# Row-tiled products, the last tile's input transposes moved behind tile 2, and layer 2 in plain fp32 in two parts

## The chip, the cores and the metric

One core of a Trainium2 chip. TensorE (PE) multiplies and transposes into PSUM, VectorE (DVE) and ScalarE (ACT) do elementwise work and copies, GpSimd (POOL) issues the gathers, SyncE (SP) issues the other transfers. Each engine runs its own list of instructions; semaphores tie them together. The metric is the device time in microseconds of one execution, the median of the runs.

## The reference

39 embedding rows of 16 numbers are looked up for each of 512 samples. Two interaction layers follow, then a three-layer MLP, all in fp32:

```python
e = stack([tbl_f[ids[:, f]] for f in range(39)], axis=1)     # 512 x 39 x 16
X0 = Xi = e
for W in (W0, W1):                       # (39*39) x 128, (39*128) x 128
    z = einsum('bmd,bnd->bdmn', X0, Xi).reshape(512, 16, -1)
    Xi = einsum('bdp,po->bod', z, W)
    res.append(Xi)
z = sum(concatenate(res, axis=1), axis=-1)                   # 512 x 256
h = concatenate([z, dense_ctx], axis=1)                      # + 16
h = maximum(h @ W_top1 + b_top1, 0)                          # 512
h = maximum(h @ W_top2 + b_top2, 0)                          # 256
y = h @ W_top3                                               # 512 x 1
```

## The kernel before, in words

The batch is cut into 4 tiles of 128 samples, a tile into 4 chunks of 32 samples (512 columns of sample and dimension).

**Gathers.** GpSimd issues one indirect DMA for each tile and field, in the order of the fields (L313). Of tiles 0 and 1 the 19 fields with small tables are picked by one-hot matmuls instead (`pick`, L678), so there are 20 + 20 + 39 + 39 = 118 gathers. ScalarE copies the first 30 fields three times and more into `emb_wrap` (`wrap`), VectorE the last nine, the late ones (`wrap_late`, L346).

**Transposes of the inputs.** TensorE transposes `emb_wrap` in four quarters (`inputs_t`, L620), ScalarE copies them to `periodic` (L519). SP then makes shifted copies of `periodic` by DMA in `left` and `pairs` (`replicas`), 9 transfers a chunk.

**Layer 1.** VectorE multiplies `pairs` with `left` (`products`, L361), seven products for a chunk, and TensorE multiplies them with the summed W0 (`layer1`, L632).

**What layer 2 takes.** For the sum over d, layer 2 needs G[n, m, b], the sum over d of X1[b, n, d] X0[b, m, d]. `chunk_t` (L645, L649) transposes X1 and X0 of a chunk so that (sample, d) lies on partitions. VectorE spreads X0 out into a block diagonal (`diagonal`, L371), and `g_products` (L662) multiplies: four groups of 8 samples, each a matmul with K = 128 and 320 columns (39 fields and a column of ones, times 8 samples). The last gives the sum of X1. The groups write four PSUM banks, the same banks as the input transposes. ScalarE copies each bank to `g_sb` (`g_copy`, L540), and the next products of a bank wait for that.

**Order on TensorE in a tile t:** layer 1 of chunks 0 and 1, chunk_t 0, layer 1 of chunk 2, chunk_t 1, g_products 0, the input transposes of tile t + 1, layer 1 of chunk 3, chunk_t 2, g_products 1, chunk_t 3, g_products 2 and 3. That is written out by hand, as is the order on each other engine; tiles 1 and 2 are one hardware loop. Nothing reorders it.

**Layer 2 and MLP.** W1 is loaded over `pairs` when tile 3 has used it. The first 13 fields are plain fp32 matmuls (L731 to L737). For 26 fields ScalarE and VectorE split weights and data in two fp32r parts, and three matmuls replace one (L742 to L744). Then come the MLP's layers in three fp32r matmuls each (L753 to L764), the last layer in fp32 and the store of the output.

Of the kernel before, what the change touches and what calls it, by code (L numbers as in the profile page):

```python
# [27 lines left out]
TILE = 128  # L28
# [10 lines left out]
GROUPS = CB // GB  # L39
QUARTERS = 4  # L40
# [19 lines left out]
L2_WHOLE = 13  # L60
L2_SPLIT = FIELDS - L2_WHOLE
W1_FIRST = KT * COLS // CIN
H1T, H2T = H1 // 128, H2 // 128


def dlrm_tower(nc, tables, ids, small_ids, small_tables, row_ids, ctx_t, w0_pq, w0_qp, w1, wt1, bt1, wt2, bt2, wt3,
# [5 lines left out]
    with ctx:  # L72
# [19 lines left out]
        emb = sb("emb", [TILE, TILES, FIELDS, DIM])  # L92
# [7 lines left out]
        room = sb("room", [128, 3 * COLS])  # L100
        x1 = sb("x1", [CIN, 2, CB, DIM])
        x1_t = sb("x1_t", [128, 2, GROUPS, CIN])
        x0_diag = sb("x0_diag", [128, 2, GROUPS, FIELDS + 1, GB])
        w0_sb = sb("w0_sb", [ROWS, KT, CIN])
        more_room = sb("more_room", [128, 3 * CIN])
# [9 lines left out]
        y_sb = flat[0:1, 0:BATCH]  # L115
        ident = sb("ident", [128, 128])
        diag = sb("diag", [128, GB])

        spare = pairs[:, :, :, :].rearrange("p c k n -> p (c k n)")
        w1_sb = spare[:, 0:FIELDS * CIN].rearrange("p (m o) -> p m o", m=FIELDS)  # L120


        g_high = sb_over("g_high", pairs_at + 4 * 2 * KT * COLS, [CIN, L2_SPLIT, BATCH], fp32r)
        g_low = sb_over("g_low", g_at, [CIN, FIELDS + 1, BATCH], fp32r)
        w1_high = sb_over("w1_high", periodic_at, [CIN, L2_SPLIT, CIN], fp32r)
        w1_low = sb_over("w1_low", pairs_at, [CIN, FIELDS, CIN], fp32r)
        wt1_at = FIELDS * CIN
# [56 lines left out]
        ps_l2, ps_h1, ps_h2, ps_y = ps_x1t, [ps_x1[0], ps_x1[1], ps_x0t, ps_in[0]], ps_in[1:3], ps_in[3]  # L184
# [15 lines left out]
        s_gathered, s_gathered_late = sem("s_gathered"), sem("s_gathered_late")  # L200
# [17 lines left out]
        s_g = sems("s_g", GROUPS)  # L218
        s_g_sb = sems("s_g_sb", GROUPS)
        s_w1_high, s_w1_low, s_g_high, s_g_low = sem("s_w1_high"), sem("s_w1_low"), sem("s_g_high"), sem("s_g_low")  # L220
        s_l2_whole = sem("s_l2_whole")
# [27 lines left out]
        def _(sp):  # L249
# [14 lines left out]
            sp.dma_start(w0_stage[:, half:2 * half], w0_qp).then_inc(s_w0, 16)  # L264

            def replicas(t, first):

                transposed = 1 if first else sp.to_reg(t + 1)
                used = None if first else sp.to_reg(t)
                read = [None if first else sp.to_reg(CHUNKS * (t - 1) + c + 1) for c in range(CHUNKS)]  # L270
                for c in range(CHUNKS):
                    if c == 0:
                        for q in range(QUARTERS):
                            sp.wait_ge(s_periodic[q], transposed)
                    if not first:
                        sp.wait_ge(s_xt, read[c])
# [4 lines left out]
                    if not first:  # L281
                        sp.wait_ge(s_l1[c], used)
                    elif c == 2:
                        sp.wait_ge(s_picked[3], 1)
# [6 lines left out]
            with sp.Fori(1, TILES) as t:  # L291
                replicas(t, False)
            w1_src = w1.rearrange("(m n) o -> n m o", n=CIN)
            sp.wait_ge(s_l1[0], TILES)
            sp.dma_start(w1_sb[:, 0:W1_FIRST, :], w1_src[:, 0:W1_FIRST, :]).then_inc(s_w1, 16)
            sp.wait_ge(s_l1[1], TILES)
            sp.dma_start(w1_sb[:, W1_FIRST:, :], w1_src[:, W1_FIRST:, :]).then_inc(s_w1, 16)
# [10 lines left out]
        def _(pool):  # L308
            pool.wait_ge(s_ids, 16)

            for t in range(TILES):
                for f in range(gathered_from(t), FIELDS):
                    pool.indirect_dma_start(  # L313
                        out=emb[:, t, f, :], out_offset=None, in_=tables[f],
                        in_offset=bass.IndirectOffsetOnAxis(ap=ids_sb[:, t, f:f + 1], axis=0),
                    ).then_inc(s_rows[t] if f < LATE else s_late_rows[t], 16)
# [3 lines left out]
                    if t >= 1 and f == LATE + 3:  # L320
                        pool.wait_ge(s_rows[t], 16 * (LATE - gathered_from(t)))
                        pool.sem_inc(s_gathered, 1)
# [492 lines left out]
```

## Time and profile before

| | |
|---|---|
| Median of 3 runs | 270.2 us (267.86 to 273.05) |
| The profiled execution | 271.76 us, its span 270.0 us |
| TensorE busy | 223.8 us (83%) |
| VectorE busy | 156.1 us (58%) |
| ScalarE busy | 99.6 us (37%) |
| GpSimd busy | 128.8 us (48%) |
| Granted clock of TensorE, mean | 0.937 |
| Moved by DMA | 35.25 MB |

The span goes from the first to the last instruction of the profiled execution. Busy shares are averages over stages that differ; the page also cuts the span into 40 slices of 6.75 us, and the timeline gives each instruction. An fp32 matmul shows as two matmul instructions with a weight load each (PEld), an fp32r matmul as one. A matmul's end in the timeline is modelled, so the pace of a series is read from one start to the next form's start.

### The profile page before, as it was taken

How to read it: one execution, taken by the hardware profiler on the slowest of the kernel's cores; microseconds unless marked ns; L12 is line 12 of the kernel's file. 1: busy time of each engine (PE TensorE's matmuls, PEld its weight loads, DVE VectorE, ACT ScalarE, POOL GpSimd, SP SyncE). 2: the span in 40 equal slices, each digit the busy share in tenths (PEclk: the TensorE clock that was granted, in tenths of full speed). 3: DMA queues.
4: the chain of work that ended last, by engine and by line, in shares of the span. 5: the costliest groups of instructions: out<-in, count | busy, mean ns of one | idle time of the engine just before them, and what ended most of it. 6: DMA issues, size and time to landing. Idle time of an engine off the chain costs nothing.

```text
span 270.0 us, 3174 instructions
## 1 busy us (share of the span) xinstructions
PE 223.8 (83%) x1046; PEld 135.3 (50%) x1046; DVE 156.1 (58%) x230; ACT 99.6 (37%) x171; POOL 128.8 (48%) x122
## 2 busy tenths in 40 slices
PE   0019377989998999959999940899999999999996
PEld 0018165354665644454744430656445565488872
DVE  0799297657725856721965720239768141999270
ACT  1353150004454504431720150527011269992032
POOL 4788778777877777877777776000000000000000
PEclk9999755799999999989999996699999999999999
DMA  6960005767516676503776600056677940000000
GB/s 165 396 183 7 6 8 153 217 212 224 175 23 196 205 189 206 168 9 101 215 225 212 218 13 7 0 158 216 214 220 237 291 149 1 0 2 0 0 0 0
DMA packets 23571, 35.25 MB, mean 131 GB/s; under 512 B 5211, under 2 KB 9147, under 8 KB 23302
## 3 DMA queue, kind: packets, MB, share of 16 engines
q1 hardware_dynamic: 19782, 34.11, 40.6%
q0 software_dynamic: 3776, 0.97, 3.6%
q8 instruction: 7, 0.11, 0.2%
q14 instruction: 6, 0.05, 0.1%
HBM read 9.51 MB, written 0.00 MB: 35 GB/s over the span
## 4 chain that ended last, share of the span: by engine, by line
POOL 46%; PE 35%; issue 14%; DMA 3%; DVE 1%; ACT 0%; DVEq 0%; POOLq 0%
POOL emb L313 46%; PE bank L632 11%; PE bank L662 6%; PE bank L737 4%; PE bank L744 2%; PE bank L743 2%; PE bank L742 2%; DMA emb<-tbl,ids_sb 2%; PE bank L620 1%; PE bank L645 1%; DMA ids_sb<-ids 1%; PE bank L649 1%; PE bank L762 1%; PE bank L769 1%; PE bank L764 1%
## 5 line engine op out<-in xcount | busy, mean ns | idle before, releaser
L313 POOL DMA_INDIRECT emb<-tbl,ids_sb x118 | 128.6, 1090 | 38.5 <-issue 35.4
L632 PE MATMUL bank<-pairs,w_sb 117*128 117x512 f32 (+1 forms) x224 | 102.8, 614 | 2.7 <-DVE pairs L361 2.0
L361 DVE TENSOR_TENSOR pairs<-pairs,left 117x512 f32<-117x512 f32 x96 | 64.2, 688 | 29.0 <-DMA pairs<-periodic 28.0
L632 PEld LDWEIGHTS bank<-pairs,w_sb 117*128 117x128 f32 (+1 forms) x224 | 43.5, 198 | 53.5 <-issue 48.7
L526 ACT COPY x<-bank 128x512 f32<-128x512 f32 x16 | 9.3, 584 | 89.7 <-PE bank L632 89.7
L662 PE MATMUL bank<-x_diag,x_t 128*128 128x320 f32 x128 | 37.7, 442 | 0.0
L620 PE MATMUL bank<-ident,emb_wrap 128*123 128x128 f32 x64 | 14.7, 408 | 19.8 <-DVE emb_wrap L346 14.5
L540 ACT COPY g_sb<-bank 128x320 f32<-128x320 f32 (+1 forms) x64 | 26.9, 427 | 7.6 <-PE bank L662 1.6
L371 DVE TENSOR_TENSOR x_diag<-bank,diag 128x1248 f32<-128x1248 f32 x16 | 23.2, 1451 | 9.8 <-PE bank L649 9.8
L662 PEld LDWEIGHTS bank<-x_diag,x_t 128*128 128x128 f32 x128 | 23.4, 190 | 8.8
L361 DVE TENSOR_TENSOR pairs<-periodic,left 117x512 f32<-117x512 f32 x16 | 11.0, 688 | 25.9 <-DMA left<-periodic 25.5
L620 PEld LDWEIGHTS bank<-ident,emb_wrap 128*123 128x123 f32 x64 | 13.9, 308 | 21.7 <-DVE emb_wrap L346 15.5
L678 PE MATMUL bank<-g_sb,pairs 128*128 128x48 bf16 x248 | 8.1, 194 | 19.5 <-DVE g_sb L396 19.5
L519 ACT COPY periodic<-bank 123x512 f32<-123x512 f32 x16 | 14.4, 1051 | 20.9 <-PE bank L620 19.8
L678 PEld LDWEIGHTS bank<-g_sb,pairs 128*128 128x128 bf16 x248 | 7.8, 103 | 20.8 <-issue 20.8
L473 DVE TENSOR_TENSOR g_low<-g_sb,g_high 128x512 fp32r<-128x512 f32 x26 | 15.7, 684 | 0.0
L593 ACT CAST g_high<-g_sb 128x512 fp32r<-128x512 f32 x26 | 13.6, 619 | 0.0
L385 DVE TENSOR_SCALAR pairs<-g_sb,row_of 128x1024 bf16<-128x1024 f16 (+1 forms) x28 | 13.1, 538 | 0.0
L645 PEld LDWEIGHTS bank<-ident,x 128*128 128x128 f32 x64 | 7.8, 140 | 8.6 <-issue 8.1
L534 ACT COPY x_t<-bank 128x512 f32<-128x512 f32 x16 | 9.4, 585 | 5.0 <-PE bank L649 4.6
L742 PE MATMUL bank<-g_high,w_low 128*128 128x512 f32 x26 | 10.5, 406 | 0.0
L737 PE MATMUL bank<-g_sb,pairs 128*128 128x512 f32 x24 | 10.5, 593 | 0.0
(62 smaller groups left out, 166.3 us busy)
## 6 DMA issues: line engine op xcount, KB each, us to landing
pairs<-periodic SPq DMA_DIRECT2D x80, 234.0 KB
left<-periodic SPq DMA_DIRECT2D x48, 78.0 KB
pairs<-periodic SPq DMA_DIRECT2D x16, 156.0 KB
emb<-tbl,ids_sb POOLq DMA_INDIRECT x118, 3.2
g_sb<-small_ids SPq DMA_DIRECT2D x1, 1216.0 KB, 6.7
pairs<-small_ids SPq DMA_DIRECT2D x1, 1216.0 KB, 12.6
pairs<-wt SPq DMA_DIRECT2D x2, 512.0 KB, 6.2
g_sb<-small_tables SPq DMA_DIRECT2D x1, 704.0 KB, 8.3
```

The lines of the kernel that those rows point to most:

```text
L313: pool.indirect_dma_start(out=emb[:, t, f, :], out_offset=None, in_=tables[f], in_offset=bass.IndirectOffsetOnAxis(ap=ids_sb[:, t, f:f + 1 ...
L361: nc.vector.tensor_tensor(z, b, a, ALU.mult).then_inc(s_z[c], 1)
L371: nc.vector.tensor_tensor(x0_diag[:, c % 2, :, 0:FIELDS, :], src[:, :, :, None].broadcast_to([128, GROUPS, FIELDS, GB]), diag[:, None, Non ...
L473: nc.vector.tensor_tensor(g_low[:, m, :], g_sb[:, m, :], g_high[:, i, :].bitcast(fp32), ALU.subtract).then_inc(s_g_low, 1)
L519: nc.scalar.copy(dst, src).then_inc(s_periodic[q], 1)
L540: nc.scalar.copy(g_sb[:, :, bass.ds(col, GB)], ps_g[g][:, 0:(FIELDS + 1) * GB].rearrange("p (m b) -> p m b", b=GB)).then_inc(s_g_sb[g], 1)
L620: last = nc.tensor.transpose(ps_in[q][0:PERIODIC, i * TILE:(i + 1) * TILE], emb_wrap[:, :, 4 * q + i], ident[:, :])
L632: last = nc.tensor.matmul(ps_x1[s][:, :], w0_sb[0:rows, k, :], pairs[0:rows, c, k, :], start=k == 0, stop=k == KT - 1)
L662: nc.tensor.matmul(ps_g[g][:, 0:(FIELDS + 1) * GB], x1_t[:, c % 2, g, :], x0_diag[:, c % 2, g, :, :].rearrange("p m b -> p (m b)"), start= ...
L678: last = nc.tensor.matmul(ps_picked[q][:, at:at + PARTS * DIM], one_hot[t][v][:, r, i, :], table_row.rearrange("p n d -> p (n d)"), start= ...
L737: last = nc.tensor.matmul(ps_l2[:, :], w1_sb[:, m, :], g_sb[:, m, :], start=False, stop=False)
L742: nc.tensor.matmul(ps_l2[:, :], w1_low[:, m, :], g_high[:, i, :], start=False, stop=False)
```

## The change

- `g_products` runs in row tiles. The partitions are cut in 4 row tiles of 32 (2 samples and 16 dimensions). Each group gives 4 matmuls with K = 32 and 80 columns, one for each row tile and into that row tile's bank; the bank's semaphore comes with the fourth group. The block diagonal has 2 columns instead of 8 for each field, and `ids` are put in another order on the host so that the outputs keep their place.
- The last tile's input transposes, its copies into `emb_wrap` and to `periodic` come after tile 2's last products instead of amid tile 2.
- Layer 2 is plain fp32 for all 39 fields. It runs once for the first 384 rows behind tile 2 (14 fields ahead of tile 3's transposes, 25 behind them), and once for the last 128 rows at the end. The sums' high and low parts are made once for each part. The splits of W1 and G are gone.
- W1 has its own place and is loaded at the start of the kernel, behind W0.
- `emb` keeps two tiles instead of four. GpSimd waits for the copies out of tile t - 2 before it gathers tile t, and signals nothing itself; ScalarE and VectorE wait for the gathered rows.
- The loops over tiles 1 and 2 are written out.

```diff
@@ vector
             def wrap_late(t):
-                dve.wait_ge(s_gathered_late, t)
+                dve.wait_ge(s_late_rows[t], 16 * (FIELDS - LATE))
...
@@ gpsimd
             for t in range(TILES):
+                if t >= 2:
+                    pool.wait_ge(s_wrap, WRAPS * (t - 1))
                 for f in range(gathered_from(t), FIELDS):
...
-                    if t >= 2 and f == 3:
-                        pool.wait_ge(s_late_rows[t - 1], 16 * (FIELDS - LATE))
-                        pool.sem_inc(s_gathered_late, 1)
...
@@ sync
             sp.dma_start(w0_stage[:, half:2 * half], w0_qp).then_inc(s_w0, 16)
+            sp.dma_start(w1_sb[:, :, :], w1.rearrange("(m n) o -> n m o", n=CIN)).then_inc(s_w1, 16)
...
@@ scalar
+            def sum_highs(cols, part):
+                act.wait_ge(s_l2, part + 1)
+                for n, src in enumerate((sum1[:, cols], ps_l2[part][:, 0:cols.stop - cols.start])):
+                    nc.scalar.copy(sum_high[n][:, cols], src).then_inc(s_sum_high, 1)
...
@@ tensor
-            def g_products(t, c, first, last=False):
+            def g_products(t, c, first, beside=False):
                 n = CHUNKS * t + c
                 pe.wait_ge(s_x1_t, n + 1)
                 pe.wait_ge(s_diag, n + 1)
                 for g in range(GROUPS):
-                    if not first or c >= 1:
-                        pe.wait_ge(s_g_sb[g], n)
-                    pe.wait_ge(s_periodic[g], t + 1 if c == 0 or last else t + 2)
-                    nc.tensor.matmul(ps_g[g][:, 0:(FIELDS + 1) * GB], x1_t[:, c % 2, g, :],
-                                     x0_diag[:, c % 2, g, :, :].rearrange("p m b -> p (m b)"),
-                                     start=True, stop=True).then_inc(s_g[g], 1)
+                    for r in range(ROW_TILES):
+                        if g == 0:
+                            if not first or c >= 1:
+                                pe.wait_ge(s_g_sb[r], n)
+                            pe.wait_ge(s_periodic[r], t + 2 if c > 0 and beside else t + 1)
+                        rows = slice(r * RT, (r + 1) * RT)
+                        out = ps_g[r][:, 0:(FIELDS + 1) * GB].rearrange("p (m b) -> p m b", b=GB)
+                        mm = nc.tensor.matmul(out[:, :, g * RB:(g + 1) * RB], x1_t[rows, c % 2, g, :],
+                                              x0_diag[rows, c % 2, g, :, :], start=True, stop=True)
+                        if g == GROUPS - 1:
+                            mm.then_inc(s_g[r], 1)
...
+            def layer2(cols, part, fields):
+                pe.wait_ge(s_w1, 16)
+                for r in range(ROW_TILES):
+                    pe.wait_ge(s_g_sb[r], cols.stop // CB)
+                out = ps_l2[part][:, 0:cols.stop - cols.start]
+                for m in fields:
+                    mm = nc.tensor.matmul(out, w1_sb[:, m, :], g_sb[:, m, cols], start=m == 0, stop=m == FIELDS - 1)
+                    if m == FIELDS - 1:
+                        mm.then_inc(s_l2, 1)
+
             def tile(t, first=False, last=False):
...
+                if last:
+                    pe.wait_ge(s_sum_low, 2)
                 layer1(t, 1, first)
...
-                if not last:
-                    inputs_t(t + 1, False)
+                beside = not last and t < BESIDE
+                if beside:
+                    inputs_t(t + 1, False, CHUNKS * t + 1)
...
+                if not beside and not last:
+                    layer2(slice(0, EARLY), 0, range(L2_FIRST))
+                    inputs_t(t + 1, False, CHUNKS * (t + 1))
+                    layer2(slice(0, EARLY), 0, range(L2_FIRST, FIELDS))
```

TensorE, from tile 2's third layer 1 to its products of chunk 1, before (inside the loop over tiles 1 and 2; `xN` is the count of matmuls, an fp32 one counted once; L632 is layer 1, L645 and L649 the chunk's transposes, L662 the g products, L620 the input transposes of the next tile):

```order
L632 MATMUL bank<-pairs,w_sb 128x512 x7
L641 REGISTER_ALU
L645 MATMUL bank<-ident,x 128x128 x4
L649 MATMUL bank<-ident,left 128x39 x4
L661 REGISTER_ALU
L662 MATMUL bank<-x_diag,x_t 128x320 x4
L615 ISA
L620 MATMUL bank<-ident,emb_wrap 123x128 x16
L632 MATMUL bank<-pairs,w_sb 128x512 x7
```

The same place of the changed kernel, and on to tile 3's layer 1 (L616 is layer 1, L629 and L633 the chunk's transposes, L650 the g products, L696 layer 2, L604 the input transposes):

```order
L616 MATMUL bank<-pairs,w_sb 128x512 x7
L629 MATMUL bank<-ident,x 128x128 x4
L633 MATMUL bank<-ident,left 128x39 x4
L650 MATMUL bank<-x_diag,x_t 128x40x2 x16
L629 MATMUL bank<-ident,x 128x128 x4
L633 MATMUL bank<-ident,left 128x39 x4
L650 MATMUL bank<-x_diag,x_t 128x40x2 x32
L696 MATMUL bank<-g_sb,w_sb 128x384 x14
L604 MATMUL bank<-ident,emb_wrap 123x128 x16
L696 MATMUL bank<-g_sb,w_sb 128x384 x25
L616 MATMUL bank<-pairs,w_sb 128x512 x14
```

The input transposes of tile 3 stand behind all of tile 2's work and the first 14 fields of layer 2, and the products are 16 small matmuls for 4 large ones.

VectorE at the end of tile 2, changed kernel (L352 is the diagonal, L327 the copy of the late rows of tile 3, L342 the products, L416 the low parts of the sums):

```order
L352 TENSOR_TENSOR x_diag<-bank,diag 128x4x78 x3
L327 COPY emb_wrap<-emb 128x144 x3
L342 TENSOR_TENSOR pairs<-periodic,left 117x512
L342 TENSOR_TENSOR pairs<-pairs,left 117x512 x5
L342 TENSOR_TENSOR pairs<-pairs,left 78x512
L416 TENSOR_TENSOR g_low<-g_sb,g_low 128x384
L416 TENSOR_TENSOR g_low<-bank,g_low 128x384
```

The copy of the late rows stood ahead of tile 2's second diagonal; now it stands behind all four, and the low parts of the first 384 rows' sums come between the products of tile 3's chunks 0 and 1.

## Rows read from the trace of the kernel before

**Rows 1.** The page: TensorE's busy time; busy tenths and granted clock in 40 slices.
```profile
PE 223.8 (83%) x1046; PEld 135.3 (50%) x1046; DVE 156.1 (58%) x230; ACT 99.6 (37%) x171; POOL 128.8 (48%) x122
...
PE   0019377989998999959999940899999999999996
...
PEclk9999755799999999989999996699999999999999
```

**Rows 2.** The page: the chain that ended last, by engine.
```profile
POOL 46%; PE 35%; issue 14%; DMA 3%; DVE 1%; ACT 0%; DVEq 0%; POOLq 0%
```

**Rows 3.** Timeline of GpSimd: start, us, instruction, count, idle time before it.
```profile
109.04 1.68 POOL L313 DMA_INDIRECT emb<-tbl,ids_sb  x1 [0.30 <-issue]
...
116.73 0.94 POOL L313 DMA_INDIRECT emb<-tbl,ids_sb  x1 [0.30 <-DMA emb<-tbl,ids_sb]
...
166.60 0.94 POOL L313 DMA_INDIRECT emb<-tbl,ids_sb  x1 [0.30 <-issue]
```

**Rows 4.** Timeline of VectorE and TensorE where they waited for gathered rows.
```profile
116.86 0.52 DVE L346 COPY emb_wrap<-emb 128x144 f32 x3 [2.50 <-POOLq L319]
117.44 3.76 PE L620 MATMUL bank<-ident,emb_wrap 128*123 128x128 f32 x16 [3.27 <-DVE emb_wrap L346]
127.76 0.60 PE L645 MATMUL bank<-ident,x 128*128 128x128 f32 x4
...
169.80 3.78 PE L620 MATMUL bank<-ident,emb_wrap 128*123 128x128 f32 x16 [11.21 <-DVE emb_wrap L346]
```

**Rows 5.** Timeline of TensorE from tile 3's first products into layer 2.
```profile
208.25 2.42 PE L662 MATMUL bank<-x_diag,x_t 128*128 128x320 f32 x8
210.51 6.17 PE L632 MATMUL bank<-pairs,w_sb 117*128 117x512 f32 x14
216.53 0.60 PE L645 MATMUL bank<-ident,x 128*128 128x128 f32 x4
...
219.68 0.60 PE L645 MATMUL bank<-ident,x 128*128 128x128 f32 x4
220.21 0.44 PE L649 MATMUL bank<-ident,left 39*128 39x39 f32 x4
220.58 4.58 PE L662 MATMUL bank<-x_diag,x_t 128*128 128x320 f32 x16
224.99 0.81 PE L731 MATMUL bank<-g_sb,pairs 128*128 128x384 f32 x2
225.76 0.46 PE L735 MATMUL bank<-g_sb,pairs 128*128 128x128 f32 x2
226.06 1.45 PE L737 MATMUL bank<-g_sb,pairs 128*128 128x512 f32 x3
```

**Rows 6.** Timeline: the MLP's first matmul, and the store of the output.
```profile
254.08 0.39 PE L753 MATMUL bank<-g_low,mlp_low 128*128 128x512 f32 x1
...
268.38 0.28 SPq L304 DMA_DIRECT2D out<-emb_wrap  x1
```

**Rows 7.** Timeline of TensorE: small bf16 matmuls, and tile 1's input transposes.
```profile
54.82 1.32 PE L678 MATMUL bank<-g_sb,pairs 128*128 128x48 bf16 x46
...
73.15 3.42 PE L620 MATMUL bank<-ident,emb_wrap 128*123 128x128 f32 x16
76.40 0.59 PE L632 MATMUL bank<-pairs,w_sb 117*128 117x512 f32 x1
```

**Rows 8.** Windows of 2 us: busy us of each engine, granted clock, DMA share, GB/s.
```profile
120.00:122.00 2.00, 2.00 (x8) 1.48 (x8) 0.00 (x0) 2.00 (x3) 1.39 (x3) 0.50 0.05 4
122.00:124.00 2.00, 2.00 (x6) 0.85 (x5) 0.00 (x0) 0.37 (x1) 1.62 (x2) 0.87 0.12 15
```

**Rows 9.** Timeline of ScalarE: four copies of products in a row.
```profile
160.11 1.41 ACT L540 COPY g_sb<-bank 128x320 f32 x4
```

**Rows 10.** Timeline of SP's queue: first and last issue of tile 3's replicas.
```profile
175.00 2.38 SPq L279 DMA_DIRECT2D left<-periodic  x3
...
199.22 4.79 SPq L288 DMA_DIRECT2D pairs<-periodic  x6
```

More of the change, by code:

```diff
@@ L440, in tile @@
                     products(t, 1, first, range(4, KT))
-                    products(t, 2, first, range(5))
-                    products(t, 2, first, range(5, KT))
+                    products(t, 2, first)
                     diagonal(t, 0, first)
                     products(t, 3, first)
-                if not first and not last:
+                beside = not last and t < BESIDE
+                if beside and not first:
                     wrap_late(t + 1)
                 diagonal(t, 1, first)
-                if not last:
+                if beside:
                     products(t + 1, 0, False, range(2))
                 diagonal(t, 2, first)
-                if not last:
+                if beside:
                     products(t + 1, 0, False, range(2, 4))
                 diagonal(t, 3, first)
+                if beside:
+                    products(t + 1, 0, False, range(4, KT))
+                elif not last:
+                    wrap_late(t + 1)
+                    products(t + 1, 0, False)
+                    sum_lows(slice(0, EARLY), 0)
                 if not last:
-                    products(t + 1, 0, False, range(4, KT))
                     products(t + 1, 1, False, range(4))
@@ L477, in _ @@
                                     ALU.subtract).then_inc(s_mlp_low, 1)
[L478 to L481 removed]
+            sum_lows(slice(EARLY, BATCH), 1)
             def h1_sum(j):
@@ L564, in tile @@
                 x1_t_copy(t, 0, first)
-                if not last:
+                beside = not last and t < BESIDE
+                if beside:
                     wrap(t + 1)
@@ L569, in tile @@
                 g_copy(t, 0)
-                if not last:
+                if beside:
                     for q in range(QUARTERS):
@@ L612, in _, with inputs_t @@
         def _(pe):
-            def inputs_t(t, first):
+            def inputs_t(t, first, g_copied=0):
                 pe.wait_ge(s_wrap, WRAPS * (t + 1))
@@ L710, in tile @@
                 g_products(t, 0, first)
-                if not last:
-                    inputs_t(t + 1, False)
+                beside = not last and t < BESIDE
+                if beside:
+                    inputs_t(t + 1, False, CHUNKS * t + 1)
                 layer1(t, 3, first)
                 chunk_t(t, 2, first)
-                g_products(t, 1, first, last)
+                g_products(t, 1, first, beside)
                 chunk_t(t, 3, first)
-                g_products(t, 2, first, last)
@@ L718, in tile @@
-                g_products(t, 3, first, last)
+                g_products(t, 2, first, beside)
+                g_products(t, 3, first, beside)
+                if not beside and not last:
+                    layer2(slice(0, EARLY), 0, range(L2_FIRST))
+                    inputs_t(t + 1, False, CHUNKS * (t + 1))
+                    layer2(slice(0, EARLY), 0, range(L2_FIRST, FIELDS))
             tile(0, first=True)
-            with pe.Fori(1, TILES - 1) as t:
+            for t in range(1, TILES - 1):
@@ L722, in _ @@
                 tile(t)
             tile(TILES - 1, last=True)
-            pe.wait_ge(s_w1, 32)
-            before_last = slice(0, (TILES - 1) * TILE)
-            last_tile = slice((TILES - 1) * TILE, BATCH)
-            for g in range(GROUPS):
-                pe.wait_ge(s_g_sb[g], CHUNKS * (TILES - 1))
-            nc.tensor.matmul(ps_l2[:, before_last], w1_sb[:, 0, :], g_sb[:, 0, before_last], start=True, stop=False)
-            for g in range(GROUPS):
-                pe.wait_ge(s_g_sb[g], CHUNKS * TILES)
@@ L746, in _ @@
-            last.then_inc(s_l2, 1)
+            layer2(slice(EARLY, BATCH), 1, range(FIELDS))
             pe.wait_ge(s_mlp_low, 1)
             for n in range(2):
-                pe.wait_ge(s_sum_low, n + 1)
+                pe.wait_ge(s_sum_low, 2 + n + 1)
                 for j in range(H1T):
```

143 lines of the change are left out of this document (51 added, 92 removed).

## The prediction

> **What bounds the kernel now.** I read the page first. TensorE is busy for 83% of the span at nearly full clock, with two holes [rows 1]. The chain that ended last is half GpSimd issuing gathers and one third TensorE [rows 2]. So there are two regimes, and the timeline shows where they meet. GpSimd issues 118 gathers without a pause of its own until 167.5 us [rows 3]. The last late rows of tile 3 set TensorE free at 169.80 after 11.21 us idle; the same happened for tile 2 at 117.44 after 3.27 us [rows 4]. After 169.80 only TensorE counts: it ends tile 2 (15 us of it), runs tile 3, starts layer 2 at 225.0, the MLP at 254.08 and the output store at 268.38 [rows 5, 6].
>
> Durations used below. Layer 1 of a chunk (L632) takes 210.51 to 216.53, 6.02 us: 14 instructions, 0.43 us each (two per fp32 matmul of 512 columns). One chunk's transposes (L645, L649) take 0.90 us. The g products (L662, eight instructions) take 208.25 to 210.51, 2.26 us: **x = 2.26 before** [rows 5]. The 16 input transposes take 73.15 to 76.40, 3.25 us [rows 7].
>
> **Gathers.** The signal that tile 2's late rows have landed is sent only in front of the gather at 116.73, though tile 2's last gather is the one at 109.04, with four rows in between [rows 3]. VectorE had waited 2.50 us for that signal [rows 4]. Now it waits for the rows themselves. The last gather of all shows how soon they land: issue at 166.60, transposes at 169.80. By that, tile 2's rows are there by 113, before VectorE is free at 114.4. So the transposes of tile 2 start 2.5 us earlier, and chunk 2's transposes in tile 1, at 127.76 before, at 125.3. I take no gain from the clock: before, it was at 1.2 GHz for some 4 us behind this idle time [rows 8], which cost about 1 us; that goes into the range. GpSimd's two new waits, ahead of gathers 41 and 80, are for copies into emb_wrap of tiles 0 and 1. Tile 0's precede its transposes and first layer 1, which lie ahead of the matmuls at 54.82; tile 1's are done when its transposes start at 73.15 [rows 7]. The gathers come near 55 (38 of them before the one at 109.04, 1.4 us apart) and at 111 us: nothing. Nor does anything else on GpSimd's queue change.
>
> **The move.** Tile 3's transposes leave tile 2's middle for its end, so tile 2's second half no longer waits for the last gather. TensorE then has no reason to be idle from 114.9 to the end, except for copies and transfers, and the sum is a sum of TensorE's work.
>
> **Row tiles, x now.** A chunk's products were four fp32 matmuls of 320 columns, K = 128; they are 16 of 80 columns, K = 32, four row tiles side by side, 32 instructions. No row shows a row tile. Floor: 32 pairs of load and matmul at the pace of the small bf16 pairs, 1.32 us for 46 [rows 7], 28.7 ns each: 0.9. Within one row tile eight pairs follow each other. A load takes about 0.11 us (226.06, the matmul behind 225.76, had to wait for two loads and two matmuls of 128 columns: 0.15 each, of which 0.107 is streaming) and 80 columns stream in 0.067 us; loads hidden: 8 x 0.11 = 0.9; not hidden: 8 x 0.177 = 1.4. Ceiling: no overlap between tiles at all, 32 times the 0.0925 us of the small fp32 transposes (220.21 to 220.58 for 4) [rows 5], 3.0, or 32 x 0.11 = 3.5. **I take x = 1.3**, by the unhidden row-tile case less a little; ends 0.9 and 3.5. The Trainium skill (TensorE: Matmul & The Clock Gate, "Measured speedup vs the span model") gives 3.07x for four row tiles of 512 columns; by it x would be 0.74 and the sum 255.6. Its page TensorEngine Tiling ("Key Properties") says that load and matmul of different tiles run in parallel, but also that changing the mode drains the engine; no run here shows either.
>
> **The copies behind them.** A bank's semaphore now comes only with the last group, so ScalarE's four copies stop running beside the products. Four copies in a row take 1.41 us [rows 9]; with 0.2 to start, 1.6. At a tile's end the order is transposes, g1, transposes, g2, g3. g2 may finish only when g1's banks are copied, and so on. To the next tile's layer 1: 0.9 + x + 1.6 + (0.1 + 0.75x) + 1.6 + (0.1 + 0.75x) = 4.3 + 2.5x, at x = 1.3 7.6 against 8.5 before. To layer 2, which needs the last copies: 6.0 + 2.5x, 9.3; before, 216.53 to 225.76 is 9.2. So at a tile's end the faster products bring almost nothing. The skill's TensorEngine Tiling ("PSUM Bottleneck") warns of just that; were the copies still hidden, three stretches would each be some 1.3 us shorter and the sum 257. VectorE's diagonals shrink from 1248 to 312 columns; they are off the path.
>
> **Layer 2.** Before: 225.0 to 254.08, 29.1 us (13 whole fp32 fields, 26 split in three) [rows 5, 6]. Now, for 384 rows, 78 instructions of 384 columns at 0.43 x 384/512 = 0.322: 9.0 us for 14 fields ahead of tile 3's transposes, 16.1 for 25 behind them. For the last 128 rows, 78 of 128 columns: streaming alone 0.107, the pair at 225.76 0.15 [rows 5]; I take 0.13 (the transposes of the same shapes, 219.68 to 220.21, have 0.1325): 10.1 us, ends 8.4 and 11.7. The splits on ScalarE and VectorE vanish beside it.
>
> **Tail.** 254.08 to 270.0 is 15.9 [rows 6]. Before, the high and low halves of sum1 were made under layer 2; now both wait for its end. Two copies and a subtraction of 128 columns, bounded by 0 and the 1.6 of four larger copies [rows 9]: 0.8. ScalarE's and VectorE's split of the MLP weights stays hidden under the 10 us.
>
> **Loads.** w1 (2.5 MB) moves from the tail to the start, behind the w0 load on SP's queue. Nothing on SP is due before the replicas, which need the transposes. I cost it at nothing; its cover is the time until those. Tile 3's replicas: issues from 175.00 to 204.0, beginning 5.2 us after its transposes [rows 10]. Now the transposes start near 178.3, so the issues end at 212.5; chunk 3's layer 1 comes at 219. Hidden by 6 us. The unrolled loops add no work.
>
> **Sum** (span): 125.3 + (4.3 + 2.5x) end of tile 1; + (25.9 + x) tile 2 up to its end (two layer 1s 12.0, transposes 0.9, layer 1 6.0, transposes 0.9, g0 x, layer 1 6.0); + (6.0 + 2.5x); + 28.4 layer 2 early with the transposes; + (25.9 + x) tile 3; + (6.0 + 2.5x); + 10.1 + 16.7 = **248.6 + 9.5x**. With x = 1.3: 260.9 against a span of 270.0. The profiled execution took 271.76, the median is 270.2; the difference of spans, 9.1, off the median gives **261 us**. As differences: -2.5 (tile 2 starts earlier), -11.2 (idle time gone), +25.1 (layer 2 ahead of tile 3), -19.0 (29.1 to 10.1 at the end), +0.8 (tail), and some -2.3 for products, tiles' ends and transposes at full clock. x adds or takes 9.5 for each microsecond. Break-even is x = 2.28, the value of before, because the copies are uncovered.
>
> **Rivals.**
> - *Row tiles half side by side* (loads in one line, 53 to 90 ns each): x from 1.7 to 2.9, 265 to 276. For it: fp32 loads show 0.11 apart even where nothing holds them. Against: they are on disjoint rows. 0.17.
> - *Row tiles not side by side at all*, the slower side: place L662's successor, price x = 3.0 to 3.5, 277 to 282; it makes the kernel slower by over 2% from x = 2.9. 32 pairs at the pace of small fp32 transposes is all it takes [rows 5]. 0.10.
> - *The clock*: in a tile's end TensorE now works 5 of 9 us in pieces. Should the clock fall to 1.2 GHz as it did behind 3.27 us idle [rows 4, 8], each of three ends costs some 2 us: 267. Against: single gaps are below 2 us. 0.08.
> - *The early w1 load* delays tile 0's rows or replicas by more than the 2 to 3 us TensorE has to spare before 114.9: 263 to 268. 0.04.
> - *Faster still*: the floor of the small bf16 pairs doesn't hold, and only streaming does, 8 x 0.067 us in a row tile: x from 0.5 to 0.9, 253 to 257. 0.08.
> - Forecast, x from 0.9 to 1.69: 257 to 264.8. 0.53.
>
> **Numbers.** A measurement of this kernel (runs 267.86 to 273.05) can tell about 2%. Under 264.8 is faster: 0.62. Within 2%: 0.27. Over 275.6: 0.11. The likeliest case with its other bounds (128-column matmuls at 0.107, clock gain 1.0, x 0.9) reaches down to 254.5, the half of the case below it to 254; the upper end takes in the half-parallel case to x = 2.2, 270. Range 254 to 270.
>
> **What would show it.** Right: L662's successor with about 1.3 us from first start to the next form; TensorE's idle 11.2 us gone and tile 3's transposes near 178; ScalarE's copies as four in a row after the products; layer 2's last stretch 10 us; chunk 3's layer 1 of tile 3 not waiting for DMA. Wrong: products of 2 us and more, transposes of tile 2 still at 117, PEclk low in tiles' ends, or layer 1 of tile 2 waiting for replicas.

## The result, and the profile after

The changed kernel takes 268.46 us (median of 20 runs, 264.84 to 272.36), the kernel before 270.77 us (20 runs); the ratio is 0.991, 95% interval 0.988 to 0.994. 261 us and a ratio of 0.966 were predicted: the direction is right, three quarters of the gain are missing, and what is left is clear of its interval but less than the 2% that the prediction took for the least a measurement tells.

The profiled execution is the longest of the 20 (272.36 us, span 270.6, mean granted clock 0.893; the medians are a span of 266.65 and a clock of 0.919), and no other of them has a trace, so a stretch is read from it, and kernels are compared by medians and ratios.

The page of the changed kernel (busy tenths of TensorE and granted clock in 40 slices of 6.77 us), to be held against [rows 1]:

```profile
span 270.6 us, 3856 instructions
...
PE   0019276989998999897899999799999999979896
...
PEclk9999657799999599979559999779999999956999
```

The hole near 160 us is gone from TensorE's row. But the clock's row, which was all nines between the gathers' holes before, has four new dips: at slices 14, 20 to 21, 26 to 27 and 36 to 37, counted from 1. A 9 is a slice at nine tenths of full speed (2.4 GHz) or more, a 5 one at 1.2 GHz.

Timeline of TensorE in the changed kernel (start, us, instruction, count, idle time before it), against [rows 4, 5]:

```profile
115.33 3.65 PE L604 MATMUL bank<-ident,emb_wrap 128*123 128x128 f32 x16 [1.58 <-DVE emb_wrap L327]
...
124.83 0.60 PE L629 MATMUL bank<-ident,x 128*128 128x128 f32 x4
...
128.99 1.09 PE L629 MATMUL bank<-ident,x 128*128 128x128 f32 x4 [2.13 <-DVE x_diag L352]
...
133.29 2.78 PE L650 MATMUL bank<-x_diag,x_t 32*128 32x80 f32 x32 [0.70 <-ACT g_sb L523]
136.00 15.37 PE L616 MATMUL bank<-pairs,w_sb 117*128 117x512 f32 x28
151.20 0.60 PE L629 MATMUL bank<-ident,x 128*128 128x128 f32 x4
...
159.12 1.13 PE L650 MATMUL bank<-x_diag,x_t 32*128 32x80 f32 x32
160.18 6.28 PE L616 MATMUL bank<-pairs,w_sb 117*128 117x512 f32 x14
166.30 0.60 PE L629 MATMUL bank<-ident,x 128*128 128x128 f32 x4
...
174.76 11.76 PE L696 MATMUL bank<-g_sb,w_sb 128*128 128x384 f32 x28 [1.18 <-ACT g_sb L523]
186.35 3.42 PE L604 MATMUL bank<-ident,emb_wrap 128*123 128x128 f32 x16
189.61 16.29 PE L696 MATMUL bank<-g_sb,w_sb 128*128 128x384 f32 x50
205.74 12.19 PE L616 MATMUL bank<-pairs,w_sb 117*128 117x512 f32 x28
...
241.96 11.85 PE L696 MATMUL bank<-g_sb,w_sb 128*128 128x128 f32 x78 [1.18 <-ACT g_sb L523]
254.61 0.47 PE L738 MATMUL bank<-g_low,mlp_low 128*128 128x512 f32 x1 [0.81 <-DVE g_low L416]
```

- The products of a chunk take 159.12 to 160.18: **x = 1.06 us**, for 2.26 before.
- Two chunks of layer 1 take 12.0 us from 205.74, but 15.2 from 136.00. The first 28 instructions of layer 2 take 11.6 us, 0.414 each; the 50 behind the transposes take 0.323 each. The same instructions are slow right behind a tile's end and fast elsewhere, and no idle time lies within either stretch. The windows below show the clock at 0.58 to 0.69 there.
- A tile's end to layer 2, 166.30 to 174.76, is 8.5 us; 6.0 + 2.5x gives 8.65. (The last products in it ran at the lower clock.)

Windows of the three tiles' ends and what follows them (busy us of each engine, then TensorE's clock, DMA share, GB/s):

```profile
124.00:136.00 12.00, 9.17 (x116) 7.57 (x114) 7.08 (x12) 4.89 (x12) 9.42 (x9) 0.69 0.68 207
172.00:182.00 10.00, 8.82 (x44) 5.50 (x44) 0.52 (x3) 3.22 (x9) 0.00 (x0) 0.66 0.01 2
236.00:248.00 12.00, 10.30 (x92) 9.96 (x91) 2.66 (x2) 5.42 (x11) 0.00 (x0) 0.58 0.01 2
```

### The profile page after: what moved, and what is told of

It reads as the page before. It is cut to its first block, busy times and chain, and to the rows that moved or that the text cites. A ratio compares the mean times of both kernels' runs of the same rounds, so it can differ in the third digit from the quotient of the medians.

```text
span 270.6 us, 3856 instructions
## 1 busy us (share of the span) xinstructions
PE 227.7 (84%) x1480; PEld 143.6 (53%) x1480; DVE 122.3 (45%) x205; ACT 79.1 (29%) x146; POOL 125.4 (46%) x122
## 4 chain that ended last, share of the span: by engine, by line
PE 49%; POOL 32%; issue 10%; DMA 4%; ACT 3%; DVE 1%; SPq 1%; ACTq 0%; DVEq 0%
POOL emb L302 32%; PE bank L616 19%; PE bank L696 15%; PE bank L650 6%; DMA pairs<-periodic 2%; PE bank L629 2%; PE bank L604 2%; ACT g_sb L523 1%; PE bank L633 1%; ACT periodic L502 1%; DMA emb<-tbl,ids_sb 1%; SPq L270 1%; DMA ids_sb<-ids 1%; PE bank L754 1%; PE bank L747 1%
## 5 line engine op out<-in xcount | busy, mean ns | idle before, releaser
L302 POOL DMA_INDIRECT emb<-tbl,ids_sb x118 | 125.2, 1061 | 38.4 <-issue 35.7
L616 PE MATMUL bank<-pairs,w_sb 117*128 117x512 f32 (+1 forms) x224 | 106.4, 630 | 3.8 <-DVE pairs L342 3.0
L342 DVE TENSOR_TENSOR pairs<-pairs,left 117x512 f32<-117x512 f32 x96 | 64.1, 691 | 31.4 <-DMA pairs<-periodic 31.0
L616 PEld LDWEIGHTS bank<-pairs,w_sb 117*128 117x128 f32 (+1 forms) x224 | 43.9, 202 | 57.1 <-issue 49.7
L696 PE MATMUL bank<-g_sb,w_sb 128*128 128x384 f32 (+1 forms) x156 | 39.9, 426 | 2.4 <-ACT g_sb L523 2.4
L696 PEld LDWEIGHTS bank<-g_sb,w_sb 128*128 128x128 f32 x156 | 27.6, 225 | 13.8 <-issue 5.0
L650 PE MATMUL bank<-x_diag,x_t 32*128 32x80 f32 x512 | 26.1, 318 | 2.4 <-ACT g_sb L523 2.4
L342 DVE TENSOR_TENSOR pairs<-periodic,left 117x512 f32<-117x512 f32 x16 | 11.1, 691 | 37.1 <-DMA left<-periodic 36.8
L523 ACT COPY g_sb<-bank 128x320 f32<-128x320 f32 x64 | 22.6, 440 | 12.5 <-PE bank L650 10.4
L650 PEld LDWEIGHTS bank<-x_diag,x_t 32*128 32x128 f32 x512 | 23.4, 220 | 3.7 <-issue 3.0
L604 PE MATMUL bank<-ident,emb_wrap 128*123 128x128 f32 x64 | 14.4, 397 | 7.6 <-DVE emb_wrap L319 5.5
L352 DVE TENSOR_TENSOR x_diag<-bank,diag 128x312 f32<-128x312 f32 x16 | 7.7, 479 | 27.6 <-PE bank L633 27.6
L604 PEld LDWEIGHTS bank<-ident,emb_wrap 128*123 128x123 f32 x64 | 13.9, 307 | 8.9 <-issue 7.0
L629 PEld LDWEIGHTS bank<-ident,x 128*128 128x128 f32 x64 | 8.0, 145 | 9.7 <-issue 9.5
L629 PE MATMUL bank<-ident,x 128*128 128x128 f32 x64 | 10.2, 284 | 2.9 <-DVE x_diag L352 2.9
L540 ACT CAST g_sb<-g_sb 128x1408 bf16<-128x1408 f32 (+1 forms) x4 | 5.2, 1312 | 11.6 <-DMA g_sb<-small_tables 8.6
```

The lines of the kernel that those rows point to most:

```text
L302: pool.indirect_dma_start(out=emb[:, t % 2, f, :], out_offset=None, in_=tables[f], in_offset=bass.IndirectOffsetOnAxis(ap=ids_sb[:, t, f:f ...
L342: nc.vector.tensor_tensor(z, b, a, ALU.mult).then_inc(s_z[c], 1)
L523: nc.scalar.copy(g_sb[:, :, bass.ds(col, GB)], ps_g[r][:, 0:(FIELDS + 1) * GB].rearrange("p (m b) -> p m b", b=GB)).then_inc(s_g_sb[r], 1)
L604: last = nc.tensor.transpose(ps_in[q][0:PERIODIC, i * TILE:(i + 1) * TILE], emb_wrap[:, :, 4 * q + i], ident[:, :])
L616: last = nc.tensor.matmul(ps_x1[s][:, :], w0_sb[0:rows, k, :], pairs[0:rows, c, k, :], start=k == 0, stop=k == KT - 1)
L629: nc.tensor.transpose(ps_x1t[:, g * CIN:(g + 1) * CIN], x1[:, c % 2, rows, :].rearrange("p b d -> p (b d)"), ident[:, :])
```

## The experiments

Three questions: is it the clock that took the gain; what lets it fall, the gaps in TensorE's work or the row-tiled matmuls; and do the other parts of the change bring what they were costed at. Ratios are to the kernel before, run on the same chip. The chips differ from one group of runs to the next, so where two changed kernels are compared, the difference of the ratios counts beside that of the medians.

**Unread matmuls at the waits.**

```diff
+            def fill(bank, n):
+                for _ in range(n):
+                    nc.tensor.matmul(ps_x1[bank][:, 0:256], w0_sb[0:ROWS, 0, :],
+                                     w0_sb[0:ROWS, 1:3, :].rearrange("p k o -> p (k o)"), start=True, stop=True)
...
                 g_products(t, 1, first, beside)
+                fill(0, (1, 4, 0, 0)[t])
                 chunk_t(t, 3, first)
+                fill(0, 1)
                 g_products(t, 2, first, beside)
+                fill(0, 1)
                 g_products(t, 3, first, beside)
+                if not beside:
+                    fill(0, 2)
```
(and `fill(1, 3 * t + 1)` ahead of the input transposes of tiles 1 and 2; that makes 22 matmuls, 44 instructions in the trace, and not the 17 of the expectation: some 9.5 us at full clock)

> The changed kernel, plus small matmuls on TensorE whose result is never read, put where TensorE waits at the tiles' ends (17 in all, 0.43 us each at full clock). Clock theory (the 8 us between the sum with the measured x, 258.7, and the runs' span of 266.5 are stretches at 1.2 GHz behind tiles' ends): the dips at the tiles' ends go, the mean granted clock rises to 0.95 or more, 262 to 265 us. Wait theory (the 8 us are waits for copies and for VectorE, the clock only follows): the clock may rise, but the time stays at 268 to 270.

Measured: 263.26 us, ratio 0.977 (0.968 to 0.987), median clock of its runs 0.958 for 0.92 of the changed kernel. More work on TensorE, and 5 us less time by the medians, 4 by the ratios. The three ends, in windows of its trace:

```profile
128.00:140.00 12.00, 11.93 (x132) 8.59 (x131) 7.04 (x11) 5.96 (x15) 9.25 (x10) 1.00 0.69 206
172.00:182.00 10.00, 9.67 (x55) 6.19 (x55) 0.52 (x3) 3.11 (x9) 0.00 (x0) 1.00 0.01 2
236.00:248.00 12.00, 11.50 (x113) 10.73 (x111) 2.29 (x1) 3.67 (x7) 0.00 (x0) 1.00 0.01 1
```

The clock theory's number came. The fill doesn't always help: behind tile 0's end of the same trace two chunks of layer 1 take 14.8 us instead of 12.0.

```profile
94.87 14.96 PE L616 MATMUL bank<-pairs,w_sb 117*128 117x512 f32 x28
...
129.75 0.60 PE L629 MATMUL bank<-ident,x 128*128 128x128 f32 x4
```

The second line is where the prediction's sum begins (chunk 2's transposes in tile 1). From there to the end of the span this kernel takes 134.9 us and the changed one 145.8 (124.83 to 270.6); the sum has 133.4. What the run doesn't tell is whether the fill helped by closing gaps or by being whole matmuls.

**The same fill on 32 rows.** The one edit to the kernel above:

```diff
-                    nc.tensor.matmul(ps_x1[bank][:, 0:256], w0_sb[0:ROWS, 0, :],
-                                     w0_sb[0:ROWS, 1:3, :].rearrange("p k o -> p (k o)"), start=True, stop=True)
+                    nc.tensor.matmul(ps_x1[bank][:, 0:256], w0_sb[0:RT, 0, :],
+                                     w0_sb[0:RT, 1:3, :].rearrange("p k o -> p (k o)"), start=True, stop=True)
```

> e1_fill with the same unread matmuls on 32 rows of the array instead of 117; their durations and places are the same. If it is the gaps in TensorE's work that let the clock fall, nothing changes: clock 0.96, 263 us. If matmuls on 32 rows do not hold the clock (then the row-tiled products themselves let it fall), the dips come back: clock 0.90 to 0.93, 267 to 270 us.

Measured: 273.06 us, ratio 1.008 (1.004 to 1.012), median clock 0.906; nearly 10 us more than with the fill on 117 rows (8 by the ratios), and slower than without any. The clock is in the range of the second theory, the time 3 us above its 267 to 270. Its windows:

```profile
128.00:140.00 12.00, 11.76 (x129) 8.96 (x128) 7.81 (x13) 6.00 (x15) 9.27 (x9) 0.85 0.73 222
172.00:182.00 10.00, 9.76 (x69) 6.50 (x66) 0.52 (x3) 4.50 (x13) 0.00 (x0) 0.66 0.01 2
236.00:248.00 12.00, 11.10 (x131) 9.88 (x127) 2.97 (x3) 6.82 (x15) 0.00 (x0) 0.76 0.01 2
```

TensorE is as busy as with the whole fill (9.76 of 10 us against 9.67) and its clock is 0.66 against 1.00. The longest wait at the ends of tiles 1 and 2 is now 0.24 us, at tile 3's 0.66:

```profile
173.26 2.56 PE L650 MATMUL bank<-x_diag,x_t 32*128 32x80 f32 x31 [0.24 <-ACT g_sb L523]
```

Closing the gaps with matmuls on 32 rows does not hold the clock.

**Whole products, and whole products with the copies held back.** The first puts the four matmuls (K = 128, 320 columns) back into the changed kernel. Its block diagonal needs more room, so it leaves out W1 of the last 15 fields (24/39 of the load is left); their matmuls, of the same number and shape, use that of the first 15. The second adds one wait:

```diff
             def g_copy(t, c):
+                act.wait_ge(s_g[GROUPS - 1], CHUNKS * t + c + 1)
```

> The changed kernel with the g products of before (4 matmuls, K = 128, 320 columns, a semaphore each). So that it fits, layer 2 uses the W1 of the first 24 fields again for the last 15 (same matmuls, W1's load is 24/39 of its size). Products cost 1.2 us more in each of 8 chunks on the path, 9.6 us, but copies run beside them, 2 to 3 us less at each of three ends. Wait theory: 269 to 271. Clock theory: TensorE has no pieces at the ends, the dips there go, 262 to 266.

> e3_no_row_tiles (whole products; layer 2 with the W1 of the first 24 fields for the last 15) with ScalarE's four copies of a chunk's products held back until its fourth matmul is done, so that TensorE waits for copies as it does in the row-tiled kernel, but its matmuls are whole. If gaps let the clock fall: clock 0.90 to 0.93, 270 us or more. If row tiles do: clock as in e3 (0.99), and the time longer by the waits alone, 3 x 2 us on the path: 270 to 273 us against e3's 266.4; the clock tells them apart.

Measured: 266.43 us, ratio 0.990 (0.986 to 0.995), median clock 0.978; and 271.28 us, 1.002 (0.998 to 1.005), median clock 0.972. Windows of the second, with the copies held back:

```profile
124.00:136.00 12.00, 11.29 (x48) 7.02 (x47) 8.91 (x12) 4.87 (x13) 9.26 (x10) 1.00 0.71 209
170.00:180.00 10.00, 7.65 (x25) 4.59 (x25) 0.52 (x3) 4.46 (x12) 0.00 (x0) 1.00 0.00 0
238.00:250.00 12.00, 9.69 (x74) 8.75 (x74) 2.29 (x1) 4.62 (x9) 0.00 (x0) 1.00 0.00 0
```

At the ends of tiles 2 and 3 TensorE waits longer here than in the changed kernel (busy 7.65 of 10 us against 8.82, gaps up to 1.59 us against 1.18) and its clock stays at 1.00. Together with the fill on 32 rows this settles the second question: at these ends the clock falls behind row-tiled products, and gaps of this length alone don't do it. (At tile 1's end the changed kernel's wait is the longer one, 2.13 us; VectorE's order, below, takes it away and the clock falls there all the same.) Not tried: products on 64 rows, or fewer of them, so how much row-tiled work it takes stays open. Held back, the copies make the two kernels differ by 5 us in the medians and 3 in the ratios; in the two traces, both at full clock there, the three ends are 0.9, 2.0 and 1.9 us longer. The prediction had put uncovered copies at 1.3 us for each end.

The first one has a second lesson. Timeline of TensorE without row tiles:

```profile
134.18 12.19 PE L616 MATMUL bank<-pairs,w_sb 117*128 117x512 f32 x28
146.20 0.60 PE L629 MATMUL bank<-ident,x 128*128 128x128 f32 x4
...
171.62 9.27 PE L689 MATMUL bank<-g_sb,w_sb 128*128 128x384 f32 x28 [0.61 <-ACT g_sb L523]
180.73 3.42 PE L604 MATMUL bank<-ident,emb_wrap 128*123 128x128 f32 x16
...
237.56 8.95 PE L689 MATMUL bank<-g_sb,w_sb 128*128 128x128 f32 x78 [0.61 <-ACT g_sb L523]
```

Products of 2.26 us, and yet tile 2 is done 3.1 us earlier than in the changed kernel's profiled execution. Over all runs this version, with its smaller load of W1, is no slower than the change (0.990 against 0.991): the row tiles bring the change nothing.

**Row tiles alone, on the kernel before.** The changed `g_products`, diagonal and order of `ids`; nothing else.

> The kernel of before with row-tiled products and nothing else. Wait theory: tiles' ends as long as before, three g0 1.2 us shorter, 268 to 270 us. Clock theory: new dips at the tiles' ends eat that, 270 to 274, with a mean clock below that of before (0.937).

Measured: 270.01 us, ratio 0.997 (0.988 to 1.006), median clock 0.903 against 0.949 of the kernel before beside it. Its clock row, against [rows 1]:

```profile
PEclk9999777699999669998959995797999986999999
```

The dips come with the row tiles and without the rest of the change, and the time is that of the kernel before within its interval: what shorter products give, they take back.

**Row tile by row tile.** The two loops of `g_products` swapped:

```diff
-                for g in range(GROUPS):
-                    for r in range(ROW_TILES):
+                for r in range(ROW_TILES):
+                    for g in range(GROUPS):
```

> The changed kernel with the 16 products of a chunk issued row tile by row tile (four of one row tile, then four of the next), so that neighbours share their rows. If 1.06 us for a chunk (33 ns a pair) comes from row tiles running side by side: 3 to 4.5 us for a chunk (0.09 to 0.14 us a pair). If small matmuls on 32 rows are simply issued at that pace: still about 1.1 us.

One run: 299.58 us. Timeline of TensorE:

```profile
71.52 2.66 PE L650 MATMUL bank<-x_diag,x_t 32*128 32x80 f32 x32
74.11 3.75 PE L604 MATMUL bank<-ident,emb_wrap 128*123 128x128 f32 x16
...
88.92 8.10 PE L650 MATMUL bank<-x_diag,x_t 32*128 32x80 f32 x64
```

The same 32 instructions take 2.59 us, 81 ns each, for 1.06 and 33 ns when neighbours lie on different rows. So they do run side by side, 2.4 times faster than one after another. The 2.59 is below the 3 to 4.5 expected, and below the prediction's two ceilings (3.0 and 3.5): its load of 0.11 us was priced too high, since a load and its 80 columns take 0.081 together. Beyond that the run is slower than 16 x 1.5 us explain; its clock is 0.868. Part of that shows in the last line: the 64 instructions from 88.92 run to 96.94, 125 ns each, without any idle time. From 84 to 96 us TensorE is busy throughout, and its clock falls from 1.00 to 0.50 in the midst of these products; two chunks of layer 1 behind them take 15.2 us. So the clock falls behind work on 32 rows without a gap of any length.

**VectorE's order.** `diagonal(t, 1..3)` ahead of `products(t + 1, 0, ...)` in tiles 0 and 1:

```diff
                 diagonal(t, 1, first)
-                if beside:
-                    products(t + 1, 0, False, range(2))
                 diagonal(t, 2, first)
-                if beside:
-                    products(t + 1, 0, False, range(2, 4))
                 diagonal(t, 3, first)
                 if beside:
-                    products(t + 1, 0, False, range(4, KT))
+                    products(t + 1, 0, False)
```

> The changed kernel with VectorE's list changed: in tiles 0 and 1 the diagonals of chunks 1, 2 and 3 come before the first products of the next tile, which wait for transfers. Wait theory: TensorE's 2.1 us wait for the diagonal at 129 and the 0.8 at 85 go; 265 to 266 us. Clock theory: these 3 us go too, and with the longest wait the dip behind tile 1's end may go as well, 3 us more: 262 to 266. If the DMA behind it decides, nothing is gained: 268.

Measured: 266.18 us, ratio 0.990 (0.979 to 1.001), median clock 0.929. The waits of 2.1 and 0.8 us are gone (0.51 us is the longest left at tile 1's end), but the clock dips stay, and the two chunks of layer 1 behind tile 1's end still take long:

```profile
126.31 0.66 PE L625 MATMUL bank<-ident,x 128*128 128x128 f32 x4
...
129.58 1.90 PE L646 MATMUL bank<-x_diag,x_t 32*128 32x80 f32 x32 [0.51 <-ACT g_sb L519]
131.41 13.99 PE L612 MATMUL bank<-pairs,w_sb 117*128 117x512 f32 x28
145.23 0.60 PE L625 MATMUL bank<-ident,x 128*128 128x128 f32 x4
```

By the medians it is 2 us, by the ratios nothing (0.990 for 0.991): what the order is worth by itself is not shown.

**All three, and all but the fill.** Diagonals first; banks 2 and 3 of chunks 1 to 3 copied by VectorE; fill at the waits (13 matmuls, not the expectation's 12). The second leaves the fill out.

```diff
+            def g_half(t, c):
+                for r in range(ROW_TILES // 2, ROW_TILES):
+                    dve.wait_ge(s_g[r], CHUNKS * t + c + 1)
+                    col = t * TILE + c * CB + r * GB
+                    nc.vector.tensor_copy(g_sb[:, :, col:col + GB],
+                                          ps_g[r][:, 0:(FIELDS + 1) * GB].rearrange("p (m b) -> p m b", b=GB)
+                                          ).then_inc(s_g_sb[r], 1)
...
             def g_copy(t, c):
-                for r in range(ROW_TILES):
+                for r in range(ROW_TILES if c == 0 else ROW_TILES // 2):
```

> The changed kernel with three edits: VectorE's diagonals first at the ends of tiles 0 and 1; two of the four copies of products (chunks 1 to 3) on VectorE; small unread matmuls at the waits (12 of 0.43 us in all). Clock theory: clock 0.96 or more, copies 0.8 us shorter at three places of each end, 258 to 261 us. Wait theory without a part of the clock: the copies and the order give 2 to 4 us over e2_dve_order, 262 to 264.

> e5_all without its unread matmuls: VectorE's diagonals first, half of the copies on VectorE, row tiles as in the change. If row-tiled products alone let the clock fall: clock 0.90 to 0.94 as in e2, and the time 263 to 265 (e2's 266.2 less 1 to 3 for shorter copies). If the waits behind them were needed for it too: clock 0.95 or more and 259 to 261.

Measured: **260.64 us, ratio 0.963 (0.958 to 0.968)**, median clock 0.974; and 264.56 us, 0.976 (0.971 to 0.981), median clock 0.932. The first beats both kernels. Its clock row has none of the dips of the changed kernel's tiles 1 to 3, and one behind tile 0 (slice 15):

```profile
span 257.0 us, 3908 instructions
...
PEclk9999859599999979999999999999999999999999
```

The windows without the fill show them again (clock 0.87, 0.73 and 0.87), although the longest wait at each end is shorter than in the change (1.44, 0.83 and 0.97 us for 2.13, 1.18 and 1.18):

```profile
124.00:136.00 12.00, 10.22 (x122) 7.17 (x120) 4.18 (x10) 4.02 (x9) 8.95 (x11) 0.87 0.63 191
166.00:176.00 10.00, 8.53 (x112) 6.67 (x111) 4.16 (x11) 5.07 (x12) 3.90 (x5) 0.73 0.05 6
230.00:242.00 12.00, 10.50 (x137) 9.21 (x136) 5.92 (x9) 5.82 (x10) 0.00 (x0) 0.87 0.01 1
```

**Layer 2 all late; transposes early.** Both on the best version. The first calls `layer2(slice(0, EARLY), 0, range(FIELDS))` at the end; the second has `BESIDE = TILES - 1` and that call behind tile 2.

> e5_all with the first 384 rows' layer 2 moved to the end, ahead of the last 128 rows'; tile 3's transposes follow tile 2 at once. If the 25 us of early layer 2 only moved work that TensorE has to do anyway (no idle time covered): 261 us, as e5_all. If they cover the replicas of tile 3 (29 us of transfers against 24 us of layer 1, and 5 us until the first): TensorE is starved by some 9 us, 268 to 271.

> e5_all with tile 3's transposes back amid tile 2 (they wait for the last gathers there), layer 2 of the first 384 rows in one piece behind tile 2. If the late transposes are what freed the 11 us of idle time: TensorE waits 9 to 12 us near 160 again and the time is 269 to 273. If the gathers had become unimportant by another way: 261.

Measured: 273.46 us, ratio 1.010 (1.005 to 1.014), and 274.35 us, 1.015 (1.008 to 1.022); 2.5 and 1.4 us above the ranges expected. What TensorE waited for in each (us in total, times, longest); of the first:

```profile
PE bank L624 <- DVE pairs L342: 14.1, 6, 6.0
```

and of the second:

```profile
PE bank L607 <- DVE emb_wrap L327: 12.2, 1, 12.2
```

The best version has 7.0 us of the first kind of wait too, so the first experiment adds 7.1: in tile 3 layer 1 starves for products whose replicas are still in transfer. That is less than the 12.8 us it lost; the clock has a part in the rest. Behind tile 1's end, up to which the two kernels have the same instructions in the same order, two chunks of layer 1 take 15.2 us in this trace (from 133.78) and 12.1 in the best version's (from 134.12). So one kernel's stretch can run at either clock in different executions, and only the medians over the runs tell what a change does to it. In the second experiment the transposes wait for the last gathers as before. Each part of the move is worth some 13 us on this version, and neither works without the other: late transposes need work to cover the replicas, and early layer 2 needs the late transposes to have an idle TensorE to fill.

## Why the prediction was wrong

The sum was 248.6 + 9.5x. With the measured x it is 258.7 as a span, 11.3 less than the kernel before, or 258.9 us as the prediction counts; the change has 268.46. Its terms against the profiled execution:

| Stretch | Sum, x = 1.06 | Trace |
|---|---|---|
| up to chunk 2's transposes in tile 1 | 125.3 | 124.8 |
| end of tile 1 | 7.0 | 11.2 |
| tile 2 up to its end | 27.0 | 30.3 |
| end of tile 2, to layer 2 | 8.7 | 8.5 |
| early layer 2, with the transposes | 28.4 | 31.0 |
| tile 3 up to its end | 27.0 | 27.1 |
| end of tile 3 | 8.7 | 9.1 |
| late layer 2 | 10.1 | 11.8 |
| tail | 16.7 | 16.8 |
| span | 258.7 | 270.6 |

- **Row tiles side by side, x = 1.3.** Right, and better: 1.06. The floor of the small bf16 pairs (28.7 ns) was nearest, 33 ns were measured. The two rivals with loads in a line fell.
- **The clock, held for unlikely (0.08) and priced at 2 us an end.** This is the step that failed: the sum has every TensorE stretch at full clock. In the profiled execution the lower clock costs 3.2 us on layer 1 behind tile 1, 2.5 on layer 2's first fields, 2.9 on its last part (11.8 against 8.9 without row tiles), and at tile 1's end part of the 4.2 us in the table (two sets of products take 2.0 and 2.7 us for 1.1). The fill gives back 5 us by the medians, 4 by the ratios; from the point where the sum starts, its trace is within 1.5 us of the sum (134.9 against 133.4), and the changed kernel's 12.4 above it. I had argued from the gaps ("single gaps are below 2 us"). The rival's number, 267, came near; its reason did not hold, since the clock fell with gaps closed and held with longer ones. The rows I had leaned on, a clock that fell behind 3.27 us idle [rows 4, 8], showed one way for it to fall and said nothing of row tiles. Of those no row existed, and I bounded their duration from both sides but not their effect on the clock.
- **The copies.** Priced right in the change: an end of 8.5 us to layer 2, with 8.65 by the formula (and 8.7 in the fill's trace, at full clock, 165.95 to 174.61). That TensorE waits there brought the wait theory up at all. What the prediction did not set beside it is the change with whole products. There each bank's copy starts early, and the end to layer 2 takes 9.2 us (162.39 to 171.62), as before, where the formula with x = 2.26 would have 11.7. With the ends of before, the prediction's own rows give such a kernel a span of some 264, only 5 us over the sum with row tiles; that was all that row tiles could win, and the clock took it (0.990 against 0.991). The break-even is a little off besides: 248.6 + 9.5x reaches 270.0 at x = 2.25, not 2.28.
- **VectorE's diagonals "off the path".** Wrong in tile 1: the third diagonal stands behind two products that wait for transfers, and with the products at 1.06 us TensorE gets there first and waits 2.13 us. A list that fitted the old pace was the next wait. The wait in tile 0 is no news: the kernel before had it too, and it lies ahead of the gathers that tile 2 waits for. The kernel before, then the changed one:

```profile
86.46 0.63 PE L645 MATMUL bank<-ident,x 128*128 128x128 f32 x4 [0.73 <-DVE x_diag L371]
...
85.29 0.63 PE L629 MATMUL bank<-ident,x 128*128 128x128 f32 x4 [0.76 <-DVE x_diag L352]
```

- **Gathers, 2.5 us earlier.** 117.44 became 115.33: 2.1.
- **The move and early layer 2.** Right, as shown by the two kernels that undo one half each. The wait of 11.2 us is gone.
- **Layer 2 at 128 columns, 10.1 us.** At full clock 8.9 (237.56 on, above), near the streaming end; in the change 11.8 because of the clock.
- **Tail, 16.7 us.** 253.8 to 270.6: 16.8.
- **Early load of w1, nothing.** No wait of the trace names it, and tile 1's transposes start at 73.04 for 73.15 before; it wasn't tried by itself.
- **The range** (254 to 270) holds 268.5 by luck: its upper side was drawn for half-parallel row tiles, and these did run side by side.

The trace is 11.9 us over the sum. The three stretches at the lower clock make 8.6 of it, the end of tile 1 4.2 (2.1 of them the wait for the diagonal); the price of layer 2's last part, 1.2 too high, is to be taken off, and the other terms add 0.3. By the medians 9.0 of the 11.3 us of gain are missing, of which the fill recovers 4 to 5. What the rest is made of isn't shown: in the fill's own trace tile 2's transposes start at 120.47, 5.1 us later than in the change, behind the dip of tile 0 and four of its own matmuls.

## What to carry to other kernels

A faster instruction is not only a shorter one: ask what it does to TensorE's clock, and read the same later instruction behind it and elsewhere; if it takes longer behind it with no wait shown, look at the granted clock of that stretch. When an engine gets faster, walk through the lists of the engines that serve it up to the next thing they wait for, because an order that just fitted becomes the next wait. And a copy that ran beside its producer is only free while the producer signals piece by piece; splitting work so that all pieces end together uncovers it.

## What the runs showed of the hardware

- Four row tiles of 32 rows (fp32, 80 columns, two instructions a matmul) run side by side: 33 ns an instruction, against 81 ns when neighbours share their rows. That agrees with the Trainium skill's TensorEngine Tiling ("Key Properties"), that loads and matmuls of different tiles run in parallel. The gain is 2.4 times within row tiles, and 2.1 times against whole matmuls (2.26 to 1.06). The 3.07 times that the Trainium skill has for 512 columns (TensorE: Matmul & The Clock Gate, "Measured speedup vs the span model") was not reached at 80 columns.
- The drain at a change of mode, which the same section of the Trainium skill's TensorEngine Tiling names, is not visible as more than 0.1 us: transposes, 32 row-tiled instructions and layer 1 follow each other without idle time (159.12, 160.18), and a chunk of layer 1 behind row-tiled products takes 6.12 us from start to start (160.18 to 166.30), for 6.02 behind whole ones in the kernel before.
- In the changed kernel's trace TensorE runs at 1.2 GHz for some 7 to 14 us at a stretch behind each tile's row-tiled products. It does so too where it is busy 9.76 of 10 us with them and with fill on 32 rows (clock 0.66), and in the midst of row-tiled products that run without any pause (row tile by row tile, 84 to 96 us). With whole matmuls and longer waits (busy 7.65 of 10 us) the clock stays at 2.4 GHz. What the chip counts is not shown by this, only that work on 32 rows did not hold the clock here and work on 117 rows mostly did: with the same instructions the clock fell behind a tile's end in one execution and held in another.
- The kernel took 5 us less by the medians (4 by the ratios) when TensorE was given some 9.5 us more work that nobody reads.
